# Row maximum and query norm of attention scores in one VectorE operation per head

**Trace summary.** One profiled execution on the slowest core, in us unless ns is written; L12 is line 12 of the kernel. 1 busy time (PEld: TensorE's weight loads), 2 busy tenths in 40 slices (PEclk: granted clock), 3 DMA queues, 4 the chain that ended last, 5 costly groups with the idle time before them and its releaser, 6 DMA issues.

```text
span 327.3 us, 5444 instructions; the slowest of 8 cores (321.2 to 327.3 us)
## 1 busy us (share of the span) xinstructions
PE 280.9 (86%) x1944; PEld 226.4 (69%) x1944; DVE 211.3 (65%) x544; ACT 154.6 (47%) x359; POOL 164.4 (50%) x156
## 2 busy tenths in 40 slices
PE   0884779895989999979996899989898989997995
PEld 0552655475766767667984899766776767886995
DVE  2248763786567768688486655565858588677571
ACT  1467330234655657466833252383838384932220
POOL 2227710249085857764035248458594947024540
PEclk9998765587999999999999799999999999998999
DMA  6999300000000000005001000340000000000101
GB/s 158 212 323 314 130 0 0 0 1 3 0 1 2 10 0 10 0 9 194 11 11 61 2 0 2 100 157 2 1 10 0 10 1 10 0 11 8 34 0 49
DMA packets 9778, 15.12 MB, mean 46 GB/s; under 512 B 1470, under 2 KB 8267, under 8 KB 9752
## 3 DMA queue, kind: packets, MB, share of 16 engines
q1 hardware_dynamic: 9464, 14.62, 14.5%
q0 software_dynamic: 288, 0.16, 0.4%
HBM read 13.63 MB, written 0.66 MB: 44 GB/s over the span
## 4 chain that ended last, share of the span: by engine, by line
PE 45%; DVE 20%; issue 12%; ACT 10%; POOL 8%; DMA 3%; SPq 1%; POOLq 0%; ACTq 0%; DVEq 0%
PE ps L1052 10%; ACT probs L688 6%; PE ps L979 5%; PE ps L925 5%; POOL rn L471 4%; PE ps L908 4%; PE ps L997 4%; PE ps L870 4%; DMA xq<-x_seq 3%; DVE rowmax L1371 3%; PE ps L1062 2%; PE ps L875 2%; DVE negmax L1375 2%; PE ps L964 2%; PE ps L954 2%
## 5 line engine op out<-in xcount | busy, mean ns | idle before, releaser
L688 ACT ACTIVATE probs<-ps,negmax,rn 128x256 f32<-128x256 f32 x80 | 44.2, 572 | 25.6 <-DVE negmax L1375 25.6
L471 POOL TENSOR_TENSOR rn<-ssum,minus_half 128x8 f32<-128x8 f32 x21 | 35.6, 1697 | 34.4 <-DVE ssum L1316 34.2
L908 PE MATMUL ps<-attn_hi_sb,xT 128*128 128x512 f32 x128 | 47.3, 420 | 3.3 <-DVE onorm L1397 3.3
L540 POOL TENSOR_TENSOR hidl<-hid,hidh 114x256 fp32r<-114x256 f32 (+3 forms) x24 | 21.2, 883 | 48.9 <-DVE hidh L1472 48.9
L1371 DVE TENSOR_REDUCE rowmax<-ps 128x2 f32<-128x512 f32 x40 | 27.3, 684 | 22.0 <-PE ps L954 22.0
L908 PEld LDWEIGHTS ps<-attn_hi_sb,xT 128*128 128x128 f32 x128 | 24.8, 194 | 12.8 <-DVE onorm L1397 5.9
L1052 PE MATMUL ps<-hnTh,w_hi 128*114 128x256 f32 (+3 forms) x96 | 31.3, 326 | 2.0 <-DVE hnTl L1459 2.0
L1052 PE MATMUL ps<-hnTh,w_lo 128*114 128x256 f32 (+3 forms) x96 | 30.2, 315 | 0.0
L1052 PE MATMUL ps<-hnTl,w_hi 128*114 128x256 f32 (+3 forms) x96 | 30.1, 314 | 0.0
L737 ACT ACTIVATE gel<-ps,cols 114x256 f32<-114x256 f32 (+3 forms) x24 | 12.7, 528 | 34.2 <-PE ps L1052 29.5
L925 PE MATMUL ps<-ident,rot 128*128 128x128 f32 x168 | 22.1, 286 | 6.5 <-ACT sq L665 5.4
(11 more groups left out here) (162 smaller groups left out, 707.4 us busy)
## 6 DMA issues: line engine op xcount, KB each, us to landing
attn_w<-wqkv SPq DMA_DIRECT2D x2, 1536.0 KB, 14.7
w_flat<-w SPq DMA_DIRECT2D x2, 1364.0 KB
w_in<-w SPq DMA_DIRECT2D x2, 570.0 KB
xq<-x_seq SPq DMA_DIRECT2D x2, 512.0 KB, 7.7
attn_w<-wo SPq DMA_DIRECT2D x2, 512.0 KB, 9.2
rows<-rows SPq DMA_DIRECT2D x1, 769.0 KB
xw<-xw SPq DMA_DIRECT2D x1, 768.0 KB, 9.6
state<-x_own SPq DMA_DIRECT2D x1, 768.0 KB, 17.4
```

The source lines that it names most:

```text
L471: pool.tensor_tensor(rn[:, t % 2, c], ssum[:, c], minus_half[:, 0:H], ALU.pow).then_inc(inverted, 1)
L540: pool.tensor_tensor(hidl[0:MW[m], m, 0:width], hid[0:MW[m], m, 0:width], f32(hidh[0:MW[m], m, 0:width]), ALU.subtract).then_inc(hid_lo, 1)
L688: act.activation(probs[:, a, i, :], ps[2 * a + i // 2][:, (i % 2) * D:(i % 2 + 1) * D], ACT.Exp, scale=rn[:, t % 2, H + h:H + h + 1], bias ...
L908: mm = pe.matmul(bank[:, :], xT[:, a, c, at:at + P], wqkv_s[b][:, c, i * INNER:(i + 1) * INNER], start=(c == n == 0), stop=(c == DC - 1 an ...
```

**Timings so far.**

| what | value |
|---|---|
| time of the profiled execution | 329.13 us |
| span of the slowest core | 327.3 us (cores 321.2 to 327.3) |
| granted TensorE clock of that core, mean | 0.937 of full speed |
| TensorE matmul busy | 280.9 us (86%) |
| VectorE busy | 211.3 us (65%) |
| ScalarE busy | 154.6 us (47%) |
| GpSimd busy | 164.4 us (50%) |
| chain that ended last | PE 45%, DVE 20%, issue 12%, ACT 10%, POOL 8% |

**Computes.**

```python
for l in range(2):
    q, k, v = split(shift_token(x) @ wqkv[l])
    q = q / clip(norm(q), 1e-12) * q_scale[l]
    k = k / clip(norm(k), 1e-12) * k_scale[l]
    q, k = rotary_xpos(q, k)
    sim = einsum('bhwid,bhwjd->bhwij', q * 8.0, look_around(k))   # 128 x 256 per window and head
    sim = where(mask, -finfo.max, sim)
    o = einsum('bhwij,bhwjd->bhwid', softmax(sim), look_around(v))
    x = x + o @ wo[l]
    h = layernorm(shift_token(x)) @ w1[l] + b1[l]
    a, g = split(h)
    x = x + (a * gelu(g)) @ w2[l] + b2[l]
```

**Patch.** The queries' table is multiplied by -1 and the masks are negated once (on ScalarE), so the scores come out negated in PSUM. Per head, one VectorE `tensor_scalar` reads 128x256 scores from PSUM, multiplies them by `rn`, takes the smaller of that and 1e30, writes the result to `probs` in SBUF and, as its accumulated output, the row minimum. The exponential then reads `probs` in place with a constant scale of -1. The mask matmuls stay. The transposes wait for each head's exponential by itself. The wait for `rn` stands ahead of the four operations of a half.

```diff
@@ scale_tables
-                        ins = dve.tensor_tensor(tab[:, l, :, i, a, :], tab[:, 0, :, i, a, :],
-                                                scale.to_broadcast((P, T, HD)), ALU.mult)
+                        ins = dve.scalar_tensor_tensor(out=tab[:, l, :, i, a, :], in0=tab[:, 0, :, i, a, :],
+                                                       scalar=(-1.0, 1.0)[i], in1=scale.to_broadcast((P, T, HD)),
+                                                       op0=ALU.mult, op1=ALU.mult)
@@ ScalarE, after x_in(1)
+            act.wait_ge(d_small, 32)
+            act.activation(mask_sb[:, :, :, :], mask_sb[:, :, :, :], ACT.Copy, scale=-1.0).then_inc(mask_ready, 1)
@@ helpers
+        def head_of(a, i):
+            return 4 * a + 2 * (i % 2) + i // 2
+        def score_of(a, i):
+            return ps[2 * a + i // 2][:, i % 2 * D:(i % 2 + 1) * D]
@@ exps
-                act.wait_ge(pT_ps, 2 * n)
                 for i in range(4):
-                    h = 4 * a + 2 * (i % 2) + i // 2
-                    act.wait_ge(bias_ready, 4 * n + 2 * a + i // 2 + 1)
-                    act.activation(probs[:, a, i, :], ps[2 * a + i // 2][:, (i % 2) * D:(i % 2 + 1) * D], ACT.Exp,
-                                   scale=rn[:, t % 2, H + h:H + h + 1], bias=negmax[:, t % 2, h:h + 1],
-                                   accum_out=lsum[:, t % 2, h:h + 1]).then_inc(exped, 1)
+                    h = head_of(a, i)
+                    act.wait_ge(maxed, 8 * n + 4 * a + i + 1)
+                    act.activation(probs[:, a, i, :], probs[:, a, i, :], ACT.Exp, scale=-1.0,
+                                   bias=minus_max[:, t % 2, h:h + 1], accum_out=lsum[:, t % 2, h:h + 1]).then_inc(exped, 1)
@@ transpose_p
+                n = q_before(l, t)
                 for i in range(4):
-                    pe.wait_ge(exped, 8 * q_before(l, t) + 4 * a + 2 * (i // 2) + 2)
+                    pe.wait_ge(maxed, 8 * n + 4 * a + 2 * (i // 2) + 2)
+                    pe.wait_ge(exped, 8 * n + 4 * a + i + 1)
@@ row_max
-                for i in range(2):
-                    heads = slice(4 * a + i, 4 * a + i + 3, 2)
-                    dve.wait_ge(scored, 4 * n + 2 * a + i + 1)
-                    dve.tensor_reduce(rowmax[:, t % 2, heads], ps[2 * a + i][:, :].rearrange("p (j k) -> p j k", j=2),
-                                      AX.X, ALU.max, negate=True).then_inc(maxed, 1)
-                    dve.wait_ge(maxed, 4 * n + 2 * a + i + 1)
-                    dve.wait_ge(q_inverted, n + 1)
-                    dve.tensor_tensor(negmax[:, t % 2, heads], rowmax[:, t % 2, heads],
-                                      rn[:, t % 2, H + heads.start:H + heads.stop:2], ALU.mult).then_inc(bias_ready, 1)
+                dve.wait_ge(q_inverted, n + 1)
+                for i in range(4):
+                    h = head_of(a, i)
+                    dve.wait_ge(scored, 4 * n + 2 * a + i // 2 + 1)
+                    dve.tensor_scalar(out=probs[:, a, i, :], in0=score_of(a, i), scalar1=rn[:, t % 2, H + h:H + h + 1],
+                                      scalar2=-MASKED, op0=ALU.mult, op1=ALU.min,
+                                      accum_out=minus_max[:, t % 2, h:h + 1]).then_inc(maxed, 1)
```

More of the change, by code:

```diff
@@ L129, in program @@
         ident = sb("ident", [P, P])
-        identb = sb("identb", [P, P], BF16)
         rows = sb("rows", [P, ROW_W])
@@ L156, in program @@
         tab = sb("tab", [P, LAYERS, T, 2, 2, HD])
+        identb = sb("identb", [P, P], BF16)
         mask_sb = sb("mask_sb", [P, 2, 2, P], BF16)
@@ L175, in program @@
         qS = sb("qS", [P, 2, HP, P], F32R)
-        negmax = sb("negmax", [P, 2, H])
-        rowmax = sb("rowmax", [P, 2, H])
+        minus_max = sb("minus_max", [P, 2, H])
         lsum = sb("lsum", [P, 2, H])
@@ L268, in program @@
             "q_prod khat_ready k_prod qT_ps kT_ps q_hi q_lo k_hi k_lo")
-        scored, maxed, bias_ready, exped, pT_ps, pTA_ready, pTB_ready, pv_done = sems(
-            "scored maxed bias_ready exped pT_ps pTA_ready pTB_ready pv_done")
+        mask_ready, scored, maxed, exped, pT_ps, pTA_ready, pTB_ready, pv_done = sems(
+            "mask_ready scored maxed exped pT_ps pTA_ready pTB_ready pv_done")
         linv_ready, linv_wide_ready, linv_spread, o_copied, on_ready, oT_ready, oTlo_ready, wo_done, x_attn = sems(
@@ L890, in _ @@
             dense()
-            pe.wait_ge(d_small, 32)
             def transpose_h(l, t, after, count):
@@ L941, in score @@
                 pe.wait_ge((pTA_ready, pTB_ready)[a], n)
+                pe.wait_ge(mask_ready, 1)
                 mask = mask_sb[:, min(t - 1, 1):min(t - 1, 1) + 1, :, :].rearrange("p x b k -> p x (b k)")
@@ L953, in score @@
                             own = slice(HD * i, HD * i + HD)
-                            mm = pe.matmul(ps[2 * a + i][:, j * D:(j + 1) * D], qS[own, b, 2 * a + j, :],
+                            mm = pe.matmul(score_of(a, 2 * i + j), qS[own, b, 2 * a + j, :],
                                            keys[own, 2 * a + j, t - 1:t + 1, :], start=False, stop=(j == 1 and part == 2))
```

**Forecast.** It took a round trip from scores through exponentials to next scores to bound the step, with VectorE's path to the key sums limiting the gain. Six times 1.1 plus 1 made about 7.5 us off: 323.2 us, range 317 to 331.

**After the run.** Run time went down by 3.5%.

The changed kernel took 319.07 us (median of 4 runs, 315.55 to 321.08) beside 331.34 us of the kernel before (median of 4 runs, one more than when the forecast was made): a ratio of 0.9651, 95% interval 0.9566 to 0.9735. Some executions of every kernel here show a lower TensorE clock on some cores; ratios leave those runs out.

What follows compares the result with a forecast made beforehand.

Steps and rivals of the forecast that it cites:

- a tiny product on VectorE no longer stalls behind GpSimd: Six of ten steps, first bank: removing the product, 1.46 us against 0.16 undisturbed, ends about 7.2 us of stalls.
- a round trip that binds the step: Where the change acts: scores, row maximum, exponentials, transposes, output projection and next scores bound the step.
- VectorE's way to the keys' sums: Stalled steps: VectorE's eight operations end at 121.0 to 121.7, key sums had started at 122.47; gain 0.8 to 1.4 us.
- The six stalled steps: Six of the ten steps, stalled at the first bank: a gain of six times 1.1 us.
- The price of the new operation: VectorE's operation per head, priced by a 128x256 out of PSUM at 0.416 us: 0.35 to 0.45 us each.
- the first exponential came 1.76 us sooner: Second step: first exponential near 117.9 instead of 119.65, 1.7 us sooner; the second half by about 1.4 us.
- The way to slower that it named: VectorE's accumulator read costs 205 ns, each head 0.62 us, giving about 337 us; slower by over 2% had chance 0.10.
- the four unstalled steps: The four other steps gain up to 0.4 us, since one head is ready before two.

**Why the prediction was right.**

The forecast was 323.2 us with a range of 317 to 331 and faster by over 2% as the likeliest outcome; 319.07 us came.

**The main cause is the one it named: a tiny product on VectorE no longer stalls behind GpSimd.** Before the change, VectorE multiplied 128x2 row maxima by the queries' norms, both in SBUF, and in six of ten steps this took up to 1.46 us instead of 0.16, ending together with a weight split of GpSimd. With nothing changed but the place of one input (a score in PSUM instead of the maximum in SBUF), all 40 products took 158 to 160 ns, and steps 2 and 3 took 15.7 us instead of 17.0, step 4 16.8 instead of 17.8: 7.0 of the 9.9 us between the cores' medians from the first row maximum to the end. With GpSimd's split moved out of two steps, these two alone fell to 15.69 us, while the same steps of the second layer stayed at 17.0 with products of 1.46 us. The kernel as a whole did not gain by that: beside the moved split, eight other VectorE products with both inputs in SBUF took 10.8 to 11.5 us instead of 3.83.

The Trainium skill, SBUF — State Buffer, section "Who interferes with whom", states that a VectorE instruction with two SBUF inputs contends with a GpSimd instruction that reads SBUF, and one with at most one SBUF input outside the two-port modes does not. The trace agrees: 1.46 us with two inputs in SBUF, 0.16 with one of them in PSUM, and 470 to 485 ns for all 80 of the new operations.

**That the stall counts in full was right; the path first named for it was not.** The forecast opened with a round trip that binds the step: scores, row maximum, exponentials, transposes, output projection, next scores. With the exponential made slower again (565 ns instead of 497) and waiting for two heads again, steps 2 to 4 kept their length to 0.01 us, so no path through the exponentials binds them. The sum, however, was priced by another path, VectorE's way to the keys' sums, from which a step was to gain 0.8 to 1.4 us, and that is the one that the runs show. In steps 2 and 3 (a step is counted from its first row maximum to the next step's) this way took 5.1 us before, 3.8 with the stall removed, 3.84 with the change, 4.62 with four undisturbed products added to the change and 5.63 with stalled ones; the step took 17.0, 15.7, 15.8, 16.6 and 17.6 us. The rest of a step is 11.9 to 12.0 us each time. The six stalled steps gave 6.6 us, as forecast (six times 1.1).

**The price of the new operation was right.** The forecast put a head at 0.35 to 0.45 us, from a 128x256 operation out of PSUM at 0.416 us; they start 0.41 us apart. In the second step the first exponential came 1.76 us sooner after the first row maximum (1.7 forecast), that of the second half 1.43 us (1.4 forecast). The way to slower that it named, a read of the accumulator as dear as ScalarE's 205 ns, did not come: the read takes 83 ns and overlaps the next head.

**One term was put in the wrong place and another left out.** The forecast gave the four unstalled steps up to 0.4 us each because the first exponential starts after one head instead of two. In step 1 it does start earlier, but the step gained only 0.09 us: there the keys' sums wait for ScalarE's squares of the keys (idle 0.30 us in front of them in layer 1). In step 5, where TensorE waits for the exponentials, more was gained than forecast: 0.7 to 0.9 us in each layer between cores whose granted clock fell at the same place (told below). The forecast took no account of the exponential itself, which fell from 572 to 499 ns. With the exponential, its waits and those of the transposes put back as before, steps 2 to 4 stayed the same, step 1 lost 0.1, and the two parts from step 5 on lost 0.75 and 1.25 us in the medians, 0.8 and 0.9 between such cores, 1.7 together. Which share of this is the shorter exponential and which the finer waits was not separated.

**About 1.7 of the 9.9 us are the clock's, which the forecast did not reckon with.** The part from step 5 of the first layer to the second took 58.1 us on six cores of the kernel before and 56.7 on the other two, and both values occur with the stall removed too; the changed kernel has 57.2 on two cores and about 56.0 on six. The traces show why. In the feed-forward work of this part the granted TensorE clock falls to its lower level (0.50, 1.2 of 2.4 GHz), after TensorE had been busy 20.6 of 23.7 us since the step's first row maximum on core 0 and 23.6 of 28.6 us on core 1. Core 0 (56.7 us) and then core 1 (58.15 us) of the kernel before; the first line of each is a stretch: its window, length, busy us of PE, weight loads, DVE, ACT and POOL (instructions in brackets), granted clock, DMA share, GB/s:

```profile
173.90:177.30 3.40, 3.40 (x19) 3.40 (x18) 2.56 (x3) 1.13 (x2) 2.36 (x2) 0.50 0.00 0
178.87 0.43 PE L1052 MATMUL ps<-hnTh,w_hi 128*114 128x384 f32 x1 [0.66 <-DVE hnTl L1459]
...
174.60:178.00 3.40, 3.34 (x11) 3.23 (x11) 2.96 (x6) 0.58 (x1) 0.00 (x0) 0.50 0.02 5
174.66 0.66 PE L1052 MATMUL ps<-hnTh,w_hi 128*114 128x384 f32 x1 [2.01 <-DVE hnTl L1459]
```

On core 0 the clock falls 23.7 us into the part, ahead of a wait for VectorE that is then 0.66 us long instead of 2.01, so the loss is made up (on both cores the wait ends 28.7 us into the part); on core 1 it falls at the end of that wait, 28.6 us in, and costs 1.4 us. All six cores with 58.1 us have the fall at 28.3 to 28.6 us, both with 56.7 at 23.7 to 23.9; in the changed kernel the two with 57.2 have it at 27.4, the six with 56.0 at 21.4 to 23.5 or not at all. In the last part, 5 to end, the clock falls midway on all cores of the kernel before (49.6 to 49.9 us) and on four of the changed one (49.0 to 49.1), and not on the other four (48.2 to 48.4). Between cores where it fell at the same places, the steps and parts together went from 241.3 to 233.1 us: 8.2 us remain for the change, against 7.5 forecast, and 6.9 of them come with the one operand alone (234.4).

**What stays open.** Why the clock falls at one place on one core and at another on the next, and whether the change moves it, was not tried: the late place occurs on 11 of 16 cores in the kernel before and the one with the stall removed, and on 2 of 16 in two profiles of the changed kernel. The rest of the distance between the medians of the runs (331.34 - 319.07 = 12.3 us) lies in the runs and cores that happened to be slowest: the span of the median core fell by 9.2 us (323.05 to 313.85), and the slowest core of before had a granted clock of 0.80 over its first 78 us, against 0.85 to 0.91 on the other seven, and began its steps last. Of the 4.1 us between the forecast and the measured time (323.2 - 319.07) the change itself thus explains under 1 us (8.2 against 7.5).

**What to carry to other kernels.**

Look at the longest instance of a tiny operation, not at its mean: 341 ns hid six stalls of up to 1.3 us among 34 products of 0.16. When such an instance ends together with a GpSimd instruction, move one of its inputs to PSUM or fold it into an operation that reads PSUM; here a single operand was worth 7 us of 331. And before a faster exponential or a finer wait is counted, find in each kind of step which wait ends last: it was worth nothing in the six stalled steps and about 1.7 us in the parts from step 5 on. Last, compare cores whose granted clock fell at the same places: here the clock alone moved a part by 1.2 to 1.4 us.

**What the runs showed of the hardware.**

- VectorE and GpSimd with two inputs each in SBUF: a 128x2 product of 0.16 us took up to 1.46 us beside a weight split, and a 128x384 product of 0.55 us up to 1.99 us. With one input of the 128x2 product in PSUM, all took 0.16 us.
- A VectorE operation out of PSUM that also gives an accumulator costs two instructions, 479 and 83 ns for 128x256, but in a row they start only 0.41 us apart. An undisturbed 128x2 product that waits for the operation ahead of it added 0.2 us, half as much as a whole head.
- ScalarE's exponential of 128x256 took 497 ns (median) out of SBUF with a constant scale and 565 ns out of PSUM with a scale per partition. Which of the two makes the difference was not separated.
- Not every GpSimd instruction holds VectorE up. In the changed kernel a subtraction with both inputs in SBUF ran inside the 1.74 us of a power of 128x8 at its usual length:

```profile
117.58 1.74 POOL L479 TENSOR_TENSOR rn<-ssum,minus_half 128x8 f32<-128x8 f32 x1 [2.71 <-DVE ssum L1327]
...
117.86 0.69 DVE L1318 TENSOR_TENSOR oT<-onorm,oT 128x512 fp32r<-128x512 f32 x1
```

  Six of the ten subtractions of each core lie wholly inside a power, and all ten took 691 to 694 ns, before the change and after it. The Trainium skill, SBUF — State Buffer, section "SBUF: two separate sides", has the shared ports held for the whole instruction; the weight splits fit this, the power does not, and the measurement decides, as far as the profile's spans of GpSimd go, which are rough.
- TensorE's matmuls of the feed-forward part started 0.17 us apart at a granted clock of 1.00 and 0.32 us apart at 0.50 (kernel before, core 1, 174.6 to 178.0 us).
